# Latent attention: the probabilities as the stationary operand of the values' products, and the softmax divided on the product

## The edit

`values` now takes each 128 x 128 block of `PT` as the stationary operand and `CV` (64 columns) as the moving one: 20 products for a block in place of 8, and the result in bank 5 has the queries on the partitions. The probabilities stay undivided: the four multiplications by the reciprocal of a unit leave `normalize`, and `values_normalized` multiplies the product of both heads by the reciprocals in one VectorE operation, from bank 5 to the new tile `OV`. TensorE transposes `OV` in four pieces back into bank 5 (`turn_values`), one step later; `values_hi` and `values_lo` follow that. `turn_probs` waits for the exponentials and not for the division.

```diff
--- before.py
+++ after.py
@@ -62,6 +62,8 @@
         work.append(("wvo", u // 4 - 1))
     if u % 2 == 0 and 4 <= u:
         work.append(("values", (u - 4) // 2))
+    if u % 2 == 1 and 5 <= u:
+        work.append(("turned", (u - 5) // 2))
     if u % 2 == 1 and (u + 3) // 2 < N_PB:
         work.append(("queries", (u + 3) // 2))
     return work
@@ -70,7 +72,7 @@
 FIRST = 2
 STEPS = range(FIRST, FIRST + UNITS)
 OUT_AT = 10
-RING_USES = {"turn": (), "absorb": ("ab",), "wvo": ("wvo",), "queries": ("q0", "q1"), "values": ()}
+RING_USES = {"turn": (), "absorb": ("ab",), "wvo": ("wvo",), "queries": ("q0", "q1"), "values": (), "turned": ()}
 
 
 def out_of(u):
@@ -167,6 +169,7 @@
             QL = sb("QL", [P, 2, 2, SEQ], F32R, att)
             PR = sb("PR", [P, 4, 1280], F32, att)
             PT = sb("PT", [P, 3, 1280], F32, att)
+            OV = sb("OV", [P, QT4, 2, CR], F32, att)
 
         s_x = [sem(f"s_x{t}") for t in range(CT + 1)]
         s_lp_in = sem("s_lp_in")
@@ -244,7 +247,8 @@
         s_mx = sem("s_mx")
         s_exp = sem("s_exp")
         s_rcp = sem("s_rcp")
-        s_norm = sem("s_norm")
+        s_ov = sem("s_ov")
+        s_ot = sem("s_ot")
         s_tr = sem("s_tr")
         s_pt = sem("s_pt")
         s_pv = sem("s_pv")
@@ -754,7 +758,7 @@
 
                     m = 3 * u + n
                     if n == 0:
-                        pe.wait_ge(s_norm, u + 1)
+                        pe.wait_ge(s_exp, 4 * (u + 1))
                     if m >= 2:
 
                         pe.wait_ge(s_pt, m - 1)
@@ -772,16 +776,22 @@
                     b = pb % 2
                     if pb >= 1:
                         pe.wait_ge(s_otlo, pb)
-                    for k in (0, 1, 3, 2):
+                    pe.wait_ge(s_pt, 3 * (2 * pb + 2))
+                    for q in range(QT4):
                         for h in range(2):
-                            if k != 3:
-
-                                pe.wait_ge(s_pt, 3 * (2 * pb + 1) + (1, 2, 3)[k])
-                            i, N = TURNED[k][2], SEQ - k * P
-                            mm = pe.matmul(bank[5][64 * h:64 * h + 64, k * P:SEQ], CV[:, 4 * b + k, :],
-                                           PT[:, (2 * pb + h) % 3, i:i + N], start=(k == 0), stop=(k == 2),
-                                           skip_group_check=True)
+                            for k in range(q + 1):
+                                i, o = TURNED[k][2] + (q - k) * P, q * P + CR * h
+                                mm = pe.matmul(bank[5][:, o:o + CR], PT[:, (2 * pb + h) % 3, i:i + P], CV[:, 4 * b + k, :],
+                                               start=(q == 0 and h == 0), stop=(k == q), skip_group_check=True)
                     mm.then_inc(s_pv, 1)
+
+                def turn_values(pb):
+
+                    pe.wait_ge(s_ov, pb + 1)
+                    for q in range(QT4):
+                        mm = pe.matmul(bank[5][:, q * P:(q + 1) * P], OV[:, q, :, :].rearrange("p h c -> p (h c)"),
+                                       ident[:], start=(q == 0), stop=True, is_transpose=True, skip_group_check=True)
+                    mm.then_inc(s_ot, 1)
 
                 def out_product(n):
 
@@ -800,7 +810,7 @@
                                            stop=(p == PAIRS - 1 and a == 1))
                     mm.then_inc(s_op, 1)
 
-                work_of = {"absorb": absorb, "wvo": value_weights, "queries": queries, "values": values}
+                work_of = {"absorb": absorb, "wvo": value_weights, "queries": queries, "values": values, "turned": turn_values}
 
                 def first_weights(t):
 
@@ -831,6 +841,8 @@
                             work_of[work](i)
                 values(N_PB - 1)
                 for n in range(out_of(STEPS[-1]) + 1, GROUPS * TT):
+                    if n == GROUPS * TT - TT + 2:
+                        turn_values(N_PB - 1)
                     if n == GROUPS * TT - 1:
                         for i in range(CT):
                             turn_x(2, 0, i)
@@ -1021,12 +1033,12 @@
                     nc.scalar.copy(PT[:, u % 3, i:i + N], bank[3 + m % 2][:, 0:N]).then_inc(s_pt, 1)
 
                 def values_hi(pb):
-                    act.wait_ge(s_pv, pb + 1)
+                    act.wait_ge(s_ot, pb + 1)
                     p, b = pb // 2, pb % 2
                     nc.scalar.copy(OT[:, p // PAIRS % 2, QT4 * b:QT4 * (b + 1), 0, p % PAIRS, :],
                                    bank[5][:].rearrange("p (t n) -> p t n", t=QT4)).then_inc(s_othi, 1)
 
-                work_of = {"absorb": absorbed, "wvo": value_weights, "queries": swapped, "values": values_hi}
+                work_of = {"absorb": absorbed, "wvo": value_weights, "queries": swapped, "turned": values_hi}
 
                 def first_weights(t):
 
@@ -1339,13 +1351,22 @@
 
                 def normalize(u):
                     dve.wait_ge(s_exp, 4 * (u + 1))
+                    if u >= 4:
+
+                        dve.wait_ge(s_ov, u // 2 - 1)
                     nc.vector.reciprocal(recip[:, u % 4], sums[:, u % 4]).then_inc(s_rcp, 1)
-                    dve.wait_ge(s_rcp, u + 1)
-                    for q in range(4):
-                        i, N = SCORE[q][2], (q + 1) * P
-                        ins = nc.vector.tensor_scalar(PR[:, u % 4, i:i + N], PR[:, u % 4, i:i + N],
-                                                      recip[:, u % 4, q:q + 1], None, ALU.mult)
-                    ins.then_inc(s_norm, 1)
+
+                def values_normalized(pb):
+
+                    dve.wait_ge(s_pv, pb + 1)
+                    dve.wait_ge(s_rcp, 2 * pb + 2)
+                    if pb >= 1:
+
+                        dve.wait_ge(s_ot, pb)
+                    r = 2 * pb % 4
+                    nc.vector.tensor_tensor(OV[:], bank[5][:].rearrange("p (q h c) -> p q h c", q=QT4, h=2),
+                                            recip[:, r:r + 2, :].rearrange("p h q -> p q h").unsqueeze(3).broadcast_to([P, QT4, 2, CR]),
+                                            ALU.mult).then_inc(s_ov, 1)
 
                 def values_lo(pb):
                     dve.wait_ge(s_othi, pb + 1)
@@ -1360,7 +1381,7 @@
                     nc.vector.tensor_tensor(xres[:, t, :], q_bank("out", n)[:], xres[:, t, :],
                                             ALU.add).then_inc(s_xadd, 1)
 
-                work_of = {"absorb": absorbed, "wvo": value_weights, "queries": rotary, "values": values_lo}
+                work_of = {"absorb": absorbed, "wvo": value_weights, "queries": rotary, "values": values_normalized, "turned": values_lo}
 
                 def first_weights(t):
 
@@ -1391,10 +1412,12 @@
                     for work, i in fills(u):
                         if work in work_of:
                             work_of[work](i)
-                values_lo(N_PB - 1)
+                values_normalized(N_PB - 1)
                 done = (GROUPS - 1) * TT
                 for n in range(out_of(STEPS[-1]) + 1, GROUPS * TT):
                     t = n - done
+                    if t == 2:
+                        values_lo(N_PB - 1)
                     if t == TT - 1:
                         inputs_lo(2, 0)
                     add_out(n)
```

## The program it belongs to

```python
kv = _rmsnorm(compressed, kv_a_ln_w) @ Wkv_b          # compressed has 64 elements per token
k_nope, v = (kv[..., :NOPE], kv[..., NOPE:])
...
scores = jnp.where(causal, scores, jnp.finfo(scores.dtype).min)
probs = jax.nn.softmax(scores, axis=-1)
o = jnp.einsum('bhqk,bhkd->bhqd', probs, v)
o = o.transpose(0, 2, 1, 3).reshape(b, s, H * VD)
return o @ Wo
```

## Where the time went without the edit

| | before |
|---|---|
| median of 3 runs | 921.77 us |
| the profiled execution's own time | 921.34 us |
| its span | 919.6 us |
| TensorE busy | 883.6 us (96%) |
| VectorE busy | 554.5 us (60%) |
| ScalarE busy | 465.9 us (51%) |
| GpSimd busy | 238.7 us (26%) |
| granted TensorE clock, mean | 0.99 |

### Its profile

How to read it: one execution, slowest core, us unless ns; L and a number is a source line. 1 busy time by engine, 2 the same in 40 slices (tenths; PEclk the granted TensorE clock), 3 DMA queues, 4 the chain that set the end, 5 groups by cost and what they waited for, 6 DMA issues and landing times.

```text
span 919.6 us, 13351 instructions
## 1 busy us (share of the span) xinstructions
PE 883.6 (96%) x4791; PEld 713.6 (78%) x4791; DVE 554.5 (60%) x1512; ACT 465.9 (51%) x1184; POOL 238.7 (26%) x292
## 2 busy tenths in 40 slices
PE   9999999998579899999999999999998899999997
PEld 8788888887566778778787787877876688888886
DVE  7777452228777777777777777777776722232222
ACT  4333210015688888878788887888876210010000
POOL 3003040003453454433544335343440030000000
PEclk9999999999889999999999999999999999999999
DMA  9964400004001110111101111010200790000001
GB/s 308 370 272 197 165 1 1 1 1 158 21 1 47 46 47 1 47 47 47 46 2 46 47 46 47 2 46 27 95 1 1 294 392 1 1 18 29 1 1 46
DMA packets 17313, 68.15 MB, mean 74 GB/s; under 512 B 2080, under 2 KB 3632, under 8 KB 14432
## 3 DMA queue, kind: packets, MB, share of 16 engines
q1 hardware_dynamic: 17120, 66.94, 19.6%
q10 hardware_dynamic: 128, 0.37, 0.1%
HBM read 47.90 MB, written 19.40 MB: 73 GB/s over the span
## 4 chain that ended last, share of the span: by engine, by line
PE 86%; ACT 6%; DVE 4%; issue 2%; POOL 1%; DMA 1%; SPq 0%; POOLq 0%; DVEq 0%; ACTq 0%
PE bank L556 26%; PE bank L579 13%; PE bank L748 12%; PE bank L798 10%; PE bank L781 7%; PE bank L766 7%; ACT PR L1013 2%; PE bank L711 2%; ACT SB L1000 2%; PE bank L726 1%; PE bank L727 1%; PE bank L729 1%; PE bank L728 1%; PE bank L730 1%; PE bank L700 1%
## 5 line engine op out<-in xcount | busy, mean ns | idle before, releaser
L556 PE MATMUL bank<-XT,W 128*128 128x512 f32 x1056 | 248.7, 390 | 2.1 <-DVE XT L1100 1.6
L556 PEld LDWEIGHTS bank<-XT,W 128*128 128x128 f32 x1056 | 197.3, 188 | 43.3 <-DVE XT L1100 2.0
L1013 ACT ACTIVATE PR<-PR,low 128x512 f32<-128x512 f32 (+3 forms) x256 | 142.3, 556 | 55.0 <-DVE low L1335 54.6
L875 ACT ACTIVATE S<-bank 128x512 f32<-128x512 f32 x44 | 26.3, 598 | 249.8 <-PE bank L556 249.8
L1138 DVE TENSOR_TENSOR H<-bank,S 128x512 f32<-128x512 f32 x44 | 30.4, 690 | 195.0 <-PE bank L556 195.0
L748 PE MATMUL bank<-KT,QH 128*128 128x512 f32 (+3 forms) x512 | 133.9, 343 | 2.0 <-DVE low L1335 2.0
L468 POOL TENSOR_TENSOR QF<-QF,SB 64x512 f32<-64x512 f32 x64 | 81.8, 1278 | 206.3 <-DVE SB L1324 203.7
L1335 DVE CUSTOM_DVE_ANT_0 PR<-bank,mask 128x512 f32<-128x512 f32 (+3 forms) x256 | 115.2, 485 | 8.2 <-PE bank L748 5.2
L766 PE MATMUL bank<-ident,PR 128*128 128x128 f32 x640 | 102.1, 274 | 9.0 <-DVE PR L1346 6.9
L579 PE MATMUL bank<-W,HH 128*128 128x512 f32 x352 | 109.4, 392 | 1.2 <-issue 1.2
L798 PE MATMUL bank<-WVO,OT 128*128 128x512 f32 x384 | 102.0, 403 | 1.3 <-DVE QF L1322 1.3
(11 more groups left out here) (117 smaller groups left out, 1143.8 us busy)
## 6 DMA issues: line engine op xcount, KB each, us to landing
w_scratch<-W SPq DMA_DIRECT2D x11, 1536.0 KB, 6.0
W<-w_scratch SPq DMA_DIRECT2D x11, 1536.0 KB, 18.9
PV<-in_pair_v SPq DMA_DIRECT2D x16, 576.0 KB, 4.0
WF<-in_ffn_w SPq DMA_DIRECT2D x10, 768.0 KB, 12.0
PQ<-in_pair_q SPq DMA_DIRECT2D x16, 448.0 KB, 4.7
out<-xres SPq DMA_DIRECT2D x2, 1024.0 KB, 4.2
xres<-in_x SPq DMA_DIRECT2D x4, 256.0 KB, 5.3
xres<-in_x SPq DMA_DIRECT2D x1, 1024.0 KB, 15.2
```

The source lines that it names most:

```text
L556: mm = pe.matmul(b[:], W[slot(j)][:, 2 * i + w, k * P:(k + 1) * P], XT[:, x, k, :], start=((k, w, x) == order[0]), stop=((k, w, x) == orde ...
L1013: nc.scalar.activation(PR[:, u % 4, i:i + N], PR[:, u % 4, i:i + N], ACT.Exp, bias=low[:, u % 4, q:q + 1], scale=-1.0, accum_out=sums[:, u ...
```

## Timing with the edit

Run time went up by 8.3%.

| | before | after |
|---|---|---|
| median | 921.32 us (920.29 to 922.2, 4 runs) | 997.67 us (997.11 to 997.96, 4 runs) |
| span of the profiled execution | 919.6 us | 995.4 us |
| TensorE busy | 883.6 us | 964.3 us |
| span less TensorE's busy time | 36.0 us | 31.1 us |

The change makes the kernel slower by 8.3%: the ratio is 1.0828, with a 95% interval of 1.081 to 1.0847. TensorE's busy time grew by 80.7 us and its idle time fell by 4.9 us, which together are the 75.8 us that the span grew. All of it lies in the attention loop: ahead of it, to 282 us, TensorE was busy for 260.81 us before and 260.79 us after, and behind it for 195.73 and 195.50 us.

The account below looks back on a forecast made before the run. TensorE was taken to bound the attention loop: 4.20 + 0.44 - 2.23 = 2.41 us a block, 77 us for 32 blocks, less 5 us of waits, on 921.8 us gives 994 us, range 972 to 1010.

Parts of the forecast that it names:

- TensorE bounds the loop: Attention loop: TensorE is busy for all 70.00 us from 420 to 490 us, so each nanosecond added there counts in full.
- Twenty products at the 0.21 us: Values' products of a block: 20 new ones, priced by the four of line 700, take 4.20 us, replacing 2.23 us.
- The old form's eight wide products run side by side: Old values' products: those of two heads fill half the array's columns each and seem to run together, 2.23 us a block.
- Four transposes, 0.44 us for a block: Transposes of the product on TensorE add 0.44 us for a block, as four of line 766 do.
- VectorE's relief, 5 us: VectorE loses 91.5 us of multiplications; 5 of TensorE's 6.9 us of waits are gained, mostly at the loop's start and end.
- The round trip of the product hides in its step: From the product over VectorE to the transposes: a step of over 6 us hides it, so nothing was added.
- The way to the other side: Values' products: stationary loads hide behind neighbouring products, cost stays 2.23 us, transposes hide, waits go: 915 us; faster had chance 0.03.

## Afterwards

### Why the prediction was right

The prediction was 994 us with a range of 972 to 1010, slower with a chance of 0.96; the kernel took 997.67 us, 76.4 us more than before.

**The main cause.** The values' products with the probabilities as stationary operand hold TensorE for 4.51 us on the mean in each of the 32 blocks, where the old form held it for 2.23 us, and TensorE is busy in nearly all of the loop. The new form is bound by its loads: 40 records for a block, each with a stationary operand of 128 columns, about 0.11 us apart whether they move 32, 64 or 128 columns. With 128 moving columns in place of 64 a block took 4.57 us on the mean and the kernel 997.58 us; with the stationary operand cut to 64 columns (half of the queries left out) a block took 2.40 us and the kernel 936.96 us. The loads of these products ran for 145.4 of the 148.2 us in which the products did. What the runs show is that the width of the stationary operand sets the spacing; that the load is the part of the work that this width lengthens is read from those busy times. The old form loads 16 operands of 64 columns for a block, hides them behind wide moving operands, and runs the two heads side by side in the halves of the array: with nothing changed but that order (one head after the other) a block took 3.9 us in place of 2.35 on TensorE's timeline and the kernel 966.48 us.

**TensorE bounds the loop, so its added work counts in full.** It held: TensorE's busy time grew by 80.7 us and the span by 75.8.

**Twenty products at the 0.21 us of the kernel's other products of this form, 4.20 us for a block.** The price came from products of the same form, and left open what sets it. The form held; the size was 4.51 us, 7% more, or 10 us for 32 blocks. About half of that comes back behind the block, where the first scores take 0.75 us in place of 0.90, a term that the sum didn't have. The four products that gave the 0.21 us are 8 records in a row at 0.105 us each, where the 40 take 0.110 or 0.115 by what stands ahead of them.

**The old form's eight wide products run side by side.** I had written "seem to"; the kernel before with one head after the other shows it, at 1.55 us for a block.

**Four transposes, 0.44 us for a block.** They show just that in the trace. With three of the four taken out the kernel took 993.02 us, not the 987 that this price gives, because the granted clock lay at 0.50 for 10 us at the end of the loop in that run.

**VectorE's relief, 5 us.** TensorE's idle time fell by 4.9 us in the changed kernel, but that the figure fits is luck. With the division alone left out of the kernel before, the gain was 2.9 us, since 3.1 of the 6.9 us of waits turned into waits for ScalarE's copies of the turned probabilities. That gain lay at the end of the loop, where the idle time fell from 2.7 to 0.2 us, and hardly at its start (17.3 to 16.4 us). In the changed kernel it is the other way round: 17.3 to 12.5 us at the start, and 2.7 to 1.5 us at the end, where a new wait takes part of it back. That the longer work of TensorE fills the time at the start is my reading; no run isolates it.

**The round trip of the product hides in its step.** It did, except for 1.5 us once, ahead of the last block's products. The sum had nothing for it.

The sum came out 3.7 us under the measured time: 77 us forecast for TensorE's stream against 80.7 us of busy time measured, and 5 us of waits against 4.9. It is closer than its terms: the products' price was 10 us too low over the kernel, the shift behind the blocks gave 5 us of it back, and the relief came from another place than it was counted for.

**The way to the other side**, that the loads hide behind neighbouring products, has the roles turned round: it is the streaming that hides behind the loads. From the 0.43 us between records of 512 columns with one head after the other, I estimate 2.1 us for the streaming of the 40 records alone; the block took 4.51.

### What to carry to other kernels

Count a TensorE form by what sets its spacing: here the width of the stationary operand (0.11 us for each record of 128 columns) with 32, 64 and 128 moving columns, so the operand with few columns belongs on the stationary side, where two products can also share the array by halves. Before work is moved from one engine to another, look in the stretch concerned at which engine is busy for all of it: 91 us taken from VectorE were worth 3 us, and 80.7 us added to TensorE cost nearly all of their length. Where a product of the same form stands in the profile, its row prices the change: here TensorE's stream grew by 80.7 us where the rows gave 77. A row is compared with one that has the same work ahead of it, as what stands ahead shifted a block by 0.2 us on the chain. And a wait that a change removes is not a gain yet: of 6.9 us that TensorE waited for the division, 3.1 us went over to the next engine in the chain.

### What the runs showed of the hardware

- The granted clock fell when products got narrower, and nothing else was changed. With 32 moving columns in place of 64 it went to about 0.5 behind or within most blocks, mostly for 3 to 7 us, though TensorE was busy for all 70.00 us between 420 and 490 us, where its mean granted clock was 0.88; the kernel was 59 us slower than the one that streams twice as much (1056.89, one run, against 997.67 us). With 64 columns, and with 128, the clock stayed at 1.00 between 420 and 490 us.
- With the transposes cut to one, a wait of 1.84 us ahead of the last block's products was followed by 10 us at 0.50. In the changed kernel a wait of 1.5 us stands at the same place and the clock stays at 1.00. Why one falls and the other doesn't, no run here shows.
- With operands that fill the whole array, the load of one record overlaps the streaming of another. Records of 128 stationary and 128 moving columns follow each other every 0.11 us, as those with 32 moving columns do. The streaming of 128 columns takes about 0.107 us of a record, an estimate from the 0.43 us between records of 512 columns, so load and streaming one after the other would not fit.
- What stands ahead of a row of products moves its border on the chain: the same 40 records took 4.41 us behind transposes and 4.61 us behind products with a stationary operand of 64 columns; with the stationary operands cut to 64 columns it was 2.47 and 2.32 us, the other way round.
